# Two attention-score operands exchanged: the maxima carried in the low part of q, and k projected after half of the second scores

**Profiler page.** One profiled execution on the slowest core, in us unless ns is written; L12 is line 12 of the kernel. 1 busy time (PEld: TensorE's weight loads), 2 busy tenths in 40 slices (PEclk: granted clock), 3 DMA queues, 4 the chain that ended last, 5 costly groups with the idle time before them and its releaser, 6 DMA issues.

```text
span 305.3 us, 7681 instructions
## 1 busy us (share of the span) xinstructions
PE 269.8 (88%) x3147; PEld 230.8 (76%) x3147; DVE 199.5 (65%) x440; ACT 143.3 (47%) x220; POOL 109.4 (36%) x172
## 2 busy tenths in 40 slices
PE   8999869889999999999979798998979797998461
PEld 8999859677879797979768696877868696877331
DVE  4786674787888678785745567574756656475654
ACT  4650414533434352525456557564666466565220
POOL 4000220102455555555614264543636272422200
PEclk9999988999999999999979889997999899899755
DMA  7999000394000000000210020111011010001241
GB/s 206 380 381 422 9 1 2 84 344 125 20 10 24 15 22 15 18 24 13 68 29 17 11 54 17 36 34 37 26 34 37 10 52 11 17 26 35 78 136 46
DMA packets 19466, 22.33 MB, mean 73 GB/s; under 512 B 2416, under 2 KB 15448, under 8 KB 19400
## 3 DMA queue, kind: packets, MB, share of 16 engines
q1 hardware_dynamic: 17671, 19.24, 20.1%
q0 software_dynamic: 1760, 2.60, 2.8%
HBM read 17.42 MB, written 5.95 MB: 77 GB/s over the span
## 4 chain that ended last, share of the span: by engine, by line
PE 69%; DVE 12%; issue 6%; ACT 6%; DMA 4%; POOL 1%; SPq 0%; DVEq 0%; POOLq 0%; ACTq 0%
PE e_ps L982 13%; PE s_ps L1065 12%; PE s_ps L982 7%; PE e_ps L1186 7%; DVE nmax L801 7%; PE m_ps L1050 5%; PE m_ps L1173 4%; PE m_ps L1131 4%; PE s_ps L1118 3%; PE e_ps L1173 2%; PE m_ps L1040 2%; PE m_ps L1142 2%; DMA x_raw<-x 2%; DMA y_rows<-y_sb,idx_u 2%; ACT hidT L588 1%
## 5 line engine op out<-in xcount | busy, mean ns | idle before, releaser
L801 DVE TENSOR_REDUCE nmax<-s_ps 128x4 fp32r<-128x884 f32 (+1 forms) x64 | 65.9, 1071 | 24.8 <-PE s_ps L1065 24.8
L573 ACT ACTIVATE probs<-s_ps 128x888 f32<-128x888 f32 (+1 forms) x64 | 54.7, 906 | 57.9 <-PE s_ps L1118 57.9
L473 POOL DMA_INDIRECT y_rows<-y_sb,idx_u x23 | 23.0, 999 | 62.5 <-PE s_ps L1118 40.2
L1131 PE MATMUL m_ps<-probs,v_aug 93*32 93x221 f32 (+1 forms) x512 | 28.8, 366 | 0.7 <-ACT probs L573 0.7
L454 POOL DMA_INDIRECT z_slots<-z,slot_u x20 | 22.6, 1128 | 16.4 <-PE s_ps L1118 11.8
L1050 PE MATMUL m_ps<-zT,wqkv_sb 128*128 128x221 f32 x64 | 17.3, 397 | 11.4 <-ACT h_sb L553 11.4
L426 POOL TENSOR_TENSOR var_eps<-mv,eps_t 128x2 f32<-128x2 f32 x16 | 3.2, 201 | 66.4 <-DVE mv L768 66.2
L1186 PE MATMUL e_ps<-w_now,hidT 128*128 128x128 f32 x184 | 25.3, 290 | 0.0
L786 DVE TENSOR_TENSOR k_lo<-m_ps,k_hi 128x442 fp32r<-128x442 f32 x16 | 9.9, 619 | 23.6 <-ACT k_hi L566 23.6
L1186 PEld LDWEIGHTS e_ps<-w_now,hidT 128*128 128x128 f32 x184 | 23.2, 203 | 1.3 <-issue 1.0
L1065 PE MATMUL s_ps<-k_hi,q_a 32*128 32x222 f32 (+1 forms) x256 | 18.5, 308 | 4.6 <-DVE nmax L801 3.3
(11 more groups left out here) (125 smaller groups left out, 619.6 us busy)
## 6 DMA issues: line engine op xcount, KB each, us to landing
w_raw<-wt SPq DMA_DIRECT2D x6, 512.0 KB, 9.5
x_raw<-x SPq DMA_DIRECT2D x6, 512.0 KB, 9.9
w_sb<-w SPq DMA_DIRECT2D x1, 2048.0 KB, 9.6
z_slots<-z SPq DMA_DIRECT2D x1, 1518.0 KB, 9.5
zs<-z_slots SPq DMA_DIRECT2D x7, 198.0 KB, 2.6
x_raw<-x SPq DMA_DIRECT2D x4, 256.0 KB, 5.1
out<-h SPq DMA_DIRECT2D x11, 64.0 KB
c_sb<-consts SPq DMA_DIRECT2D x1, 599.0 KB, 11.6
```

The lines of the kernel that those rows point to most:

```text
L473: g.indirect_dma_start(y_dram, bass.IndirectOffsetOnAxis(ap=idx_u[:, at:at + 1], axis=0), y_sb[:, i, :], None).then_inc(y_out, 16)
L573: s.activation(probs[0:n, blk, 2 * f:2 * f + 2].rearrange("p t u n -> p t (u n)"), s_ps[0:n, 2 * f:2 * f + 2, 0:2 * NE], ACT.Exp, scale=DH ...
L801: v.tensor_reduce(nmax[0:n, blk, 2 * f:2 * f + 2, 0:2], src, AX_X, ALU.max, negate=True).then_inc(max_ready, 1)
L1131: mm = pe.matmul(bank[32 * t:32 * t + 32, :], v_aug[0:n, b % 2, blk, HALF * r + t, :], probs[0:n, blk, t, r, 0:N], start=(blk == 0), stop= ...
```

**Starting point.**

| what | value |
|---|---|
| time, median of 3 runs | 309.08 us (306.54 to 309.54) |
| the profiled execution's own time | 307.14 us |
| span of that execution | 305.3 us |
| PE busy | 269.8 us (88%) |
| DVE busy | 199.5 us (65%) |
| ACT busy | 143.3 us (47%) |
| POOL busy | 109.4 us (36%) |
| mean granted TensorE clock | 0.935 of full speed |
| chain that ended last, by engine | PE 69%, DVE 12%, issue 6%, ACT 6%, DMA 4% |

**Computes.**

```python
h = tok_embed(x)                       # patches of 8, 16, 32 frames, stride p/2: 127 + 63 + 31 = 221 tokens of 128
q, k, v = layernorm(h) @ w_qkv.T       # 8 heads of 16
scores = q @ k.T / sqrt(16)
h = h + softmax(scores) @ v @ w_agg.T + b_agg
# experts, on the first 1024 tokens, top 2 of 8:
y = gelu(layernorm(h)[token] @ w1[e]) @ w2[e]
out = h; out[token] += weight * y
```

**Patch.**

- The roles of the operands are exchanged. Before, q held high and low together (high in rows 0 to 15 of each 32, low in the others), and k had a `k_hi` and a `k_lo`. Now k holds both (`k_a`), and q has `q_hi` and `q_lo`. A new tensor `k_b` holds the high part of k in its upper 16 rows and a constant one in a free row; it is made by a new VectorE operation, `k_unit`.
- `take_max` takes the place of `nmaxT_copy`: it writes the turned maxima into the free rows of `q_lo`, over two heads' halves. The selecting matmuls, eight for each block of second scores, are gone.
- TensorE's `project_k` stands behind the second scores of block 0 instead of ahead of them.
- In the expert cycles ScalarE copies h (`h_copy`) ahead of `q_high` instead of behind it.
- `route_slots` moves within cycle 0, ahead of k's low part, and `v_copy(0)` and `lo_x(7)` move behind the first maxima; `PLAN` moves matmuls of the patch embedding between gaps.
- `y_sb` has two buffers, each with a semaphore of its own; `y_evac`, `hT_evac`, `zsT_evac` and `zs_turn` move within a cycle; GpSimd's addition of the bias waits for the normalized z.

```diff
-PLAN = {-2: (0, 28, 0, 0, 0), -1: (4, 8, 0, 2, 6), 0: (18, 10, 0, 14, 6), 1: (0, 10, 0, 18, 20), 2: (0, 10, 0, 18, 20),
-        3: (0, 10, 0, 18, 20), 4: (0, 10, 0, 18, 20), 5: (0, 10, 0, 18, 20), 6: (0, 10, 0, 18, 20)}
+PLAN = {-2: (0, 28, 0, 0, 0), -1: (4, 8, 0, 2, 6), 0: (18, 8, 0, 10, 12), 1: (4, 10, 0, 14, 20), 2: (4, 10, 0, 14, 20),
+        3: (4, 10, 0, 14, 20), 4: (4, 10, 0, 14, 20), 5: (4, 10, 0, 14, 20), 6: (4, 10, 0, 14, 20)}
...
-        y_sb = sb("y_sb", [P, ROUND, P])
+        y_sb = sb("y_sb", [P, 2, ROUND, P])
...
@@ stage1 (GpSimd)
-                pool.wait_ge(h_ready, b + 1)
+                pool.wait_ge(z_ready, b * 2 + 2)
...
@@ ScalarE
             def q_high(b):
                 act.wait_ge(q_done, b + 1)
-                s.activation(q_a[:, b % 2, :, 0:N], m_ps[:, 0, 0:2 * N].rearrange("p (u n) -> p u n", u=2),
-                             ACT.Copy, scale=c_sb[:, C_SGN:C_SGN + 1]).then_inc(q_hi_ready, 1)
+                s.copy(q_hi[:, b % 2, :, 0:N],
+                       m_ps[:, 0, 0:2 * N].rearrange("p (u n) -> p u n", u=2)).then_inc(q_hi_ready, 1)
 
             def k_high(b):
                 act.wait_ge(k_done, b + 1)
-                s.copy(k_hi[:, b % 2, :, 0:N],
-                       m_ps[:, 1, 0:2 * N].rearrange("p (u n) -> p u n", u=2)).then_inc(k_hi_ready, 1)
+                s.activation(k_a[:, b % 2, :, 0:N], m_ps[:, 1, 0:2 * N].rearrange("p (u n) -> p u n", u=2),
+                             ACT.Copy, scale=c_sb[:, C_SGN:C_SGN + 1]).then_inc(k_hi_ready, 1)
...
                 if experts:
                     load_table(ACT.Exp)
+                if experts and c + 2 < BATCH:
+                    h_copy(c + 2)
                 if 0 <= c + 1 < BATCH:
                     q_high(c + 1)
-                if c + 2 < BATCH:
+                if not experts and c + 2 < BATCH:
                     h_copy(c + 2)
...
@@ VectorE
+            def k_unit(b):
+
+                dve.wait_ge(k_hi_ready, b + 1)
+                v.scalar_tensor_tensor(out=k_b[:, b % 2, :, 0:N], in0=k_a[:, b % 2, :, 0:N].bitcast(F32),
+                                       scalar=c_sb[:, C_UP:C_UP + 1],
+                                       in1=c_sb[:, C_UNIT:C_UNIT + 2].unsqueeze(2).to_broadcast([P, 2, N]),
+                                       op0=ALU.mult, op1=ALU.add).then_inc(k_b_ready, 1)
...
-            def nmaxT_copy(b):
+            def take_max(b):
+
                 dve.wait_ge(max_placed, b + 1)
-                v.tensor_copy(nmaxT[:], m_ps[:, 2, 0:NE]).then_inc(nmaxT_ready, 1)
+                v.scalar_tensor_tensor(out=q_lo[:, b % 2, :, 0:N], in0=q_lo[:, b % 2, :, 0:N].bitcast(F32),
+                                       scalar=c_sb[:, C_UP:C_UP + 1],
+                                       in1=m_ps[:, 2, 0:N].unsqueeze(1).to_broadcast([P, 2, N]),
+                                       op0=ALU.mult, op1=ALU.add).then_inc(max_in, 1)
...
-                if n:
-                    dve.wait_ge(y_out, 16 * TILES_BEFORE[n])
-                v.tensor_copy(y_sb[:, 0:m, :].rearrange("p i d -> p (i d)"), e_ps[:, 0:m * P]).then_inc(y_ready, 1)
+                if n >= 2:
+                    dve.wait_ge(y_out[n % 2], 16 * sum(ROUND_TILES[n % 2:n:2]))
+                v.tensor_copy(y_sb[:, n % 2, 0:m, :].rearrange("p i d -> p (i d)"), e_ps[:, 0:m * P]).then_inc(y_ready, 1)
...
             for c in range(-2, BATCH + 1):
                 n = c - E0
+                if (c - 1, 1) in UNIT_ENDS:
+                    hT_evac(UNIT_ENDS[(c - 1, 1)])
+                y_evac(n - 1)
                 if 0 <= c < BATCH:
                     maxima(c, 0)
-                if (c - 1, 1) in UNIT_ENDS:
-                    hT_evac(UNIT_ENDS[(c - 1, 1)])
+                if c == 0:
+                    v_copy(0)
+                    lo_x(7)
...
                 if 0 <= c < BATCH:
-                    nmaxT_copy(c)
+                    take_max(c)
...
+                if n >= 0:
+                    zsT_evac(n + 1)
                 if c - 1 >= 0:
                     norm(c - 1)
-                if n >= 0:
-                    zsT_evac(n + 1)
                 if 0 <= c + 1 < BATCH:
                     q_low(c + 1)
                 if c + 2 < BATCH:
                     ln_stats(c + 2)
+                if c == 0:
+                    route_slots()
                 if 0 <= c + 1 < BATCH:
+                    k_unit(c + 1)
                     k_low(c + 1)
...
@@ TensorE
-                q, kh, kl = q_a[:, b % 2], k_hi[:, b % 2], k_lo[:, b % 2]
                 for u in range(2):
-                    four(s_ps, q, kh, blk, u, True, False)
-                    mm = four(s_ps, q, kl, blk, u, False, True)
+                    four(s_ps, q_hi[:, b % 2], k_a[:, b % 2], blk, u, True, False)
+                    mm = four(s_ps, q_lo[:, b % 2], k_b[:, b % 2], blk, u, False, True, DH)
                 mm.then_inc(s1_done, 1)
...
                 for u in range(2):
-                    four(s_ps, kh, q, blk, u, u == 0, False)
-                    four(s_ps, kl, q, blk, u, False, False)
-
-            def s2_maxima(b, blk):
-                n = TILE_N[blk]
-                pe.wait_ge(nmaxT_ready, b + 1)
+                    four(s_ps, k_a[:, b % 2], q_hi[:, b % 2], blk, u, u == 0, False)
+                pe.wait_ge(max_in, b + 1)
                 for u in range(2):
-                    for t in range(HALF):
-                        rs = slice(32 * t, 32 * t + 32)
-                        mm = pe.matmul(s_ps[0:n, t, u * NE:(u + 1) * NE], sel_r[rs, u, 0:n], nmaxT[rs, :],
-                                       start=False, stop=(u == 1))
+                    mm = four(s_ps, k_b[:, b % 2], q_lo[:, b % 2], blk, u, False, u == 1)
                 mm.then_inc(s2_done, 1)
...
                 if n:
-                    pe.wait_ge(hidT_ready, TILES_BEFORE[n])
+                    pe.wait_ge(hidT_ready, TILES_BEFORE[n - 1] + 2)
...
                 if here:
                     place_max(c)
-                if ahead1:
-                    project_k(c + 1)
                 if n >= 0:
                     zs_turn(n + 1)
                 tok_some(pm)
                 if here:
-                    s2_products(c, 0)
-                    s2_maxima(c, 0)
+                    s2(c, 0)
+                if ahead1:
+                    project_k(c + 1)
                 tok_some(p3)
```

More of the change, by code:

```diff
@@ L105 @@
 C_IDS = C_LOW + 1
-C_SEL = C_IDS + COLS
-C_END = C_SEL + 2 * P
+C_UNIT = C_IDS + COLS
+C_UP = C_UNIT + 2
+C_END = C_UP + 1
 def piece_cols(piece):
@@ L169, in build @@
         c_sb = sb("c_sb", [P, C_END])
-        sel_r = sb("sel_r", [P, 2, P], F32R)
         ident_r = sb("ident_r", [P, P], F32R)
@@ L182, in build @@
         zT = sb("zT", [P, N])
-        q_a = sb("q_a", [P, 2, 2, NE], F32R)
-        k_hi = sb("k_hi", [P, 2, 2, NE], F32R)
-        k_lo = sb("k_lo", [P, 2, 2, NE], F32R)
+        q_hi = sb("q_hi", [P, 2, 2, NE], F32R)
+        q_lo = sb("q_lo", [P, 2, 2, NE], F32R)
+        k_a = sb("k_a", [P, 2, 2, NE], F32R)
+        k_b = sb("k_b", [P, 2, 2, NE], F32R)
         v_aug = sb("v_aug", [P, 2, 2, HEADS, 32])
         nmax = sb("nmax", [P, 2, HALF, 32], F32R)
-        nmaxT = sb("nmaxT", [P, NE], F32R)
         probs = sb("probs", [P, 2, HALF, 2, NE])
@@ L285, in build @@
         k_hi_ready, k_ready, v_ready = sem("k_hi_ready"), sem("k_ready"), sem("v_ready")
+        k_b_ready = sem("k_b_ready")
         s1_done, max_ready = sem("s1_done"), sem("max_ready")
-        max_placed, nmaxT_ready = sem("max_placed"), sem("nmaxT_ready")
+        max_placed, max_in = sem("max_placed"), sem("max_in")
         s2_done, probs_ready = sem("s2_done"), sem("probs_ready")
@@ L302, in build @@
         w1_ready, w2_ready, hid_done, hidT_ready = sem("w1_ready"), sem("w2_ready"), sem("hid_done"), sem("hidT_ready")
-        y_done, y_ready, y_out = sem("y_done"), sem("y_ready"), sem("y_out")
+        y_done, y_ready = sem("y_done"), sem("y_ready")
+        y_out = [sem(f"y_out{i}") for i in range(2)]
         combined, final_out = sem("combined"), sem("final_out")
@@ L366, in load_y @@
             def load_y():
-                sp.wait_ge(y_out, 16 * N_TILES)
+                for i in range(2):
+                    sp.wait_ge(y_out[i], 16 * sum(ROUND_TILES[i::2]))
                 y = y_dram[0:T_FFN * TOP_K].rearrange("(n k) d -> n (k d)", k=TOP_K)
@@ L412, in _ @@
             g.memset(mhalf_t[:], -0.5)
-            for part in (q_a, k_hi, k_lo):
+            for part in (q_hi, q_lo, k_a, k_b):
                 g.memset(part[:, :, :, N:NE].bitcast(F32), 0.0)
@@ L473, in scatter_y @@
                 g.indirect_dma_start(y_dram, bass.IndirectOffsetOnAxis(ap=idx_u[:, at:at + 1], axis=0),
-                                     y_sb[:, i, :], None).then_inc(y_out, 16)
+                                     y_sb[:, n % 2, i, :], None).then_inc(y_out[n % 2], 16)
             def fetch_w1(n, lo, hi):
@@ L707, in prepare_consts @@
```

(50 more changed lines are left out.)

**Forecast.** The prediction took PE, 88% busy and most of the chain of waits, to bound the kernel. Gains of 22 us less 2.5 us of cost, near 20 us, gave 290 us, range 282 to 300 us.

**After the run.** The edit saved 8.8% of the run time.

The changed kernel takes 281.38 us (median of 4 runs, 280.39 to 282.85) against 309.06 us before. The ratio is 0.912, with a 95% interval of 0.906 to 0.919: 27.7 us less. Ratios and intervals are the recorded comparison of fast runs; they can differ by 0.4% from the quotient of the two medians printed beside them.

The account below looks back on a forecast made before the run.

Parts of the forecast that it names:

- the 11.4 us wait for h: PE's k projection in expert cycles stands until ScalarE has copied q, then h; about 10 us was forecast to go.
- the low clock behind the wait: In about five of eight expert cycles, matmuls after PE's idle time run at half speed; 3 us gain forecast.
- the removed selecting matmuls: 32 groups on PE at 0.22 us, or 0.43 us at low clock; about 7 us forecast, nearly all on the path.
- four patch matmuls ahead of the second first-score block: In patch cycles they fill the gap where PE waits for the maxima; 1 to 2 us of 3.3 us forecast.
- routing in cycle 0: Routing put ahead of k in cycle 0; about 1 us gain forecast.
- the new VectorE work: Placing the maxima, 0.6 instead of 0.39 us, and a further 0.5 us operation for k; 2 to 3 us cost forecast.
- The danger named in the forecast: k's late projection holds the next cycle's first scores by 1.5 us in 16 cycles, giving 312 us; slower had 0.04.

**Why the prediction fell short.**

The main cause of the 27.7 us is the order of the work, shown by the kernel before with every change of order and none of the other changes: 281.63 us, 0.915 of the kernel before, where the full change has 0.912. Most of it is one move: with the k projection put behind the second scores of block 0, and nothing else, the kernel took 289.93 us instead of 305.08 us.

The prediction had 20 us, by these steps:

- Forecast: about 10 us of the 11.4 us wait for h disappears. Right in mechanism, 2 us too small. With the k projection behind the second scores of block 0 and h copied ahead of q, and nothing else, the wait is gone and an expert cycle takes 14.29 us. With the old order, and matmuls of zeros in the wait so that the clock stays high, it takes 16.05 us. That is 1.76 us in each of seven cycles, about 12 us.
- Forecast: the low clock behind the wait costs 3 us. Right in kind, and half the size or less. With the wait filled by six matmuls of zeros the kernel gained 6.3 us by the medians, 8.2 us by the seven cycles of the profiled executions. I had read two groups of products at half speed and not the whole stretch at the low clock; the windows show 1.6 us more in each slow cycle, and up to 1.9 us.
- Forecast: the removed selecting matmuls give about 7 us on PE, nearly all on the path. Wrong. This is the term most oversized. In block 1 they do disappear from the path: its second scores go from 0.80 to 0.59 us by the chains. In block 0 the second scores take 0.86 us before and 0.89 us after, since they now end behind the 0.68 us operation that places the maxima. In cycles 2 to 6 nothing is gained: they fill 71.8 us before and 71.5 us after, and PE waits up to 0.4 us there for the same operation. What an expert cycle gains is 0.29 us, against the kernel with the same order and the old operands.
- Forecast: four patch matmuls ahead of the second first-score block give 1 to 2 us of the 3.3 us wait for the maxima. Wrong as a gain of its own. Of the 3.3 us, 1.8 us was a single wait in cycle 1, which the order of the routing takes away, and cycles 2 to 6 had only 1.0 us of it. That wait falls, but the cycles stay at 14.3 us: the placing of the maxima took its place as the wait, and the kernel with the orders alone and the old `PLAN` has the same cycles.
- Forecast: routing in cycle 0 gives about 1 us. The routing was about right: cycle 1, which it delayed, falls by 1.6 us. The step left out the rest of cycle 0, and fell short by 4.4 us. The order of VectorE's work, changed alone, gave 5.0 us. I had passed over the copy of the finished patch unit: it stood behind the maxima, kept PE waiting 2.6 us and left 18 matmuls at a granted clock of 0.60. With VectorE's order changed, cycle 0 falls by 3.35 us.
- Forecast: the new VectorE work costs 2 to 3 us. The two operations take 0.68 us each, where 0.6 and 0.5 us were forecast. The placing of the maxima has its cost, and it is the one that eats most of the gain of the selecting matmuls. The operation for k holds little: PE's waits for k's late part (`k_a`) after are 0.7 us in all. The danger named in the forecast, late k parts that hold each next cycle's first scores by 1.5 us, did not come.

Put together by the lengths of the cycles in the profiled executions, whose spans differ by 25.9 us (forecast in brackets): 12.3 us from the wait (10), 8.2 us from the clock in the expert cycles (3), 5.4 us in cycles 0 and 1 (1), and 1.9 us for the exchange with its new VectorE work and the new `PLAN` (7 and 1.5 less 2.5). Cycle 7 gives back 2.5 us, which was not forecast, and the stretches ahead of cycle 0 and behind cycle 13 give 0.5 us. So the time fell out of the range because the clock and cycle 0 were sized too small, by 5.2 and 4.4 us. That the miss is not larger is luck in part: the exchange, sized 4 us too large, and the loss in cycle 7 stand against them.

The page "TensorE: Matmul & The Clock Gate" of the Trainium skill, section "Part 1: The HAM clock gate", says that a monitor sets the clock by how busy the engine has lately been. The kernel before with 6 or 13 matmuls of zeros in each wait for h agrees: they alone keep the granted clock at 1.00 in cycles 7 to 13.

**What to carry to other kernels.**

Before removing matmuls from a busy TensorE, look for the instruction at which it stands still and ask what ready work stands behind it in its queue; here two moved lines gave 15.2 us, and 256 removed matmuls some 2 us. Price a wait by the whole cycle, the slow matmuls behind it included, and read the clock cycle by cycle: here the low clock added 6.3 us (5 to 9 us) to 11.4 us of wait. When an operation is taken off one engine by enlarging one on another that the first waits for, set the two durations side by side first.

**What was not expected of the hardware.**

- A wait of 1.6 us, once in a cycle of 16 us, is enough to bring the clock from 2.4 to 1.2 GHz for part of some cycles and not of others: in the kernel before, the cycles of 17.5 to 18.0 us and those of 16.05 us have the same wait for h and differ by the clock (0.90 against 1.00 in the mean). Behind the wait the granted clock of a slow cycle is 0.50 (208.5 to 209.5 us).
- The first expert cycle of the changed kernel still pays for standing still. This kernel transposes the gathered rows ahead of the product with the probabilities, and PE waits 1.9 us there for a DMA. Its chain (start us, us, what):

```profile
143.10 3.10 PE m_ps L1145 x32
146.20 0.59 PE s_ps L1087 x13
```

  The same 32 matmuls take 1.64 us in the later cycles. This cycle is 18.07 us long, where the kernel before with the moves of the k projection, of h and of VectorE's work, and without this one, has 15.22 us. That this move alone makes the 2.85 us was read from the two traces and not run.
- A switch of ScalarE's table takes 1.28 us, and the next activation starts 0.02 us later (in one expert cycle of the changed kernel, the load runs from 192.45 to 193.73 us and the next activation starts at 193.75 us). The Trainium skill, "ScalarE: Activation LUTs", section "What ACT_TABLE_LOAD costs", states about 1283 ns for the load and a drain of about 1380 ns more. The first figure agrees; of a drain of that length this trace shows nothing, and the measurement decides.
- A product over 16 rows costs here what one over 32 rows costs: the four matmuls with the low part take 0.27 to 0.28 us over 16 rows after the change and over 32 rows before, in the first scores of block 1.
